# Scattering q and k into their stacked layout in four stages instead of two, with a rearranged opening of the kernel

**Profiler page.** One profiled execution on the slowest core, in us unless ns is written; L12 is line 12 of the kernel. 1 busy time (PEld: TensorE's weight loads), 2 busy tenths in 40 slices (PEclk: granted clock), 3 DMA queues, 4 the chain that ended last, 5 costly groups with the idle time before them and its releaser, 6 DMA issues. The chain is left out here.

```text
span 372.9 us, 6236 instructions; the slowest of 8 cores (364.8 to 372.9 us)
## 1 busy us (share of the span) xinstructions
PE 327.1 (88%) x2328; PEld 181.4 (49%) x2351; DVE 217.2 (58%) x622; ACT 142.3 (38%) x294; POOL 78.7 (21%) x155
## 2 busy tenths in 40 slices
PE   1998999898899999889989996797887899989994
PEld 0553566464564334254544432244643355567873
DVE  7426863578446444368886854486772876164433
ACT  0631766213334212155133311142432177737540
POOL 7344876200110000040001010105233212310001
PEclk9999999989999999999999999696999999989998
DMA  7340001994000000036000000000004000000000
GB/s 184 114 117 3 3 7 44 336 306 167 0 0 1 2 0 0 0 103 216 3 2 0 0 2 0 1 0 0 2 0 127 2 2 5 3 0 2 0 0 14
DMA packets 7282, 16.47 MB, mean 44 GB/s; under 512 B 1294, under 2 KB 5438, under 8 KB 6741
## 3 DMA queue, kind: packets, MB, share of 16 engines
q0 software_dynamic: 1856, 11.75, 10.0%
q1 hardware_dynamic: 5107, 4.26, 4.4%
q10 hardware_dynamic: 290, 0.07, 0.1%
HBM read 13.12 MB, written 0.13 MB: 36 GB/s over the span
## 5 line engine op out<-in xcount | busy, mean ns | idle before, releaser
L534 PE MATMUL PS<-CB 128*128 128x512 bf16 x192 | 51.5, 396 | 5.4 <-PEq L323 2.5
L522 POOL TENSOR_TENSOR small<-small 128x2 f32<-128x2 f32 (+1 forms) x22 | 15.2, 703 | 170.4 <-DVE small L499 103.6
L976 ACT ACTIVATE PR<-PS 128x512 f32<-128x512 f32 x64 | 37.5, 596 | 18.4 <-PE PS L962 11.4
L534 PEld LDWEIGHTS PS<-CB 128*128 128x128 bf16 x203 | 20.2, 101 | 25.5 <-issue 9.4
L903 DVE TENSOR_REDUCE MX<-PS 128x1 f32<-128x512 f32 x32 | 21.1, 688 | 12.1 <-PE PS L880 11.5
L896 DVE CUSTOM_DVE_ANT_0 MASKED<-PS,CB 128x256 bf16<-128x256 f32 (+1 forms) x64 | 21.1, 388 | 8.3 <-PE PS L876 4.3
L1435 ACT ACTIVATE PR<-PS 128x512 f32<-128x512 f32 x23 | 13.6, 597 | 32.2 <-PE PS L1391 32.1
L1195 DVE TENSOR_TENSOR PR<-PS,CF 128x512 f32<-128x512 f32 x32 | 20.1, 682 | 4.9 <-PE PS L1119 4.9
L544 PE MATMUL PS<-CF,A 128*128 128x128 f32 x34 | 8.6, 334 | 15.9 <-DVE A L511 15.6
L1590 DVE TENSOR_TENSOR PR<-PR,PS 128x512 f32<-128x512 f32 x17 | 10.9, 684 | 17.4 <-PE PS L1525 17.4
L1569 ACT ACTIVATE PR<-PS,b1g,wall_L 128x256 f32<-128x256 f32 x34 | 16.8, 562 | 9.4 <-DVE PR L1590 8.6
(11 more groups left out here) (286 smaller groups left out, 643.8 us busy)
## 6 DMA issues: line engine op xcount, KB each, us to landing
into_L<-in_inL POOLq DMA_DIRECT2D x1, 2176.0 KB, 22.3
EARLY<-in_downL POOLq DMA_DIRECT2D x1, 2176.0 KB, 13.4
EARLY<-in_inL POOLq DMA_DIRECT2D x1, 1792.0 KB, 7.7
into_L<-in_inL POOLq DMA_DIRECT2D x1, 1152.0 KB, 13.6
QK_A<-BIG SPq DMA_DIRECT2D x8, 128.0 KB
wall_L<-in_wL SPq DMA_DIRECT2D x1, 905.5 KB, 9.6
EARLY<-in_downL POOLq DMA_DIRECT2D x1, 896.0 KB, 9.8
wall_L<-in_wL POOLq DMA_DIRECT2D x1, 707.0 KB, 5.7
```

The source lines that it names most:

```text
L522: g.tensor_tensor(small[:, factor, ts], small[:, var, ts], small[:, 7, ts], ALU.pow).then_inc(S("norm_rstd"), 1)
L534: pe.matmul(bank(b), cb("ident"), cb("mask_k"), start=True, stop=True, skip_group_check=True)
L976: act.activation(PR[:, n % 8, :], bank(3 + n % 2), ACT.Exp, scale=SCALE).then_inc(S(a + ".exp"), 1)
```

**Old kernel.**

| | before |
|---|---|
| time, median of 2 runs | 389.92 us (389.71 to 390.13) |
| time of the profiled execution | 374.73 us |
| its span on the slowest core (core 2) | 372.9 us (all cores 364.8 to 372.9) |
| TensorE matmul busy | 327.1 us (88%) |
| VectorE / ScalarE / GpSimd busy | 217.2 / 142.3 / 78.7 us |
| granted TensorE clock, mean over the cores | 0.968 to 0.977 |
| 16 DMA engines busy, 13 to 28 us | 0.41 (105 GB/s) |

**Task.**

```python
def _swa(xn, Wqkv, bqkv, Wp, bp):          # "a", inside layer 0
    qkv = xn @ Wqkv + bqkv
    q, k, v = jnp.split(qkv, 3, axis=-1)
    ...
    scores = jnp.einsum('bhnre,bhnse->bhnrs', qb, kc) / np.float32(np.sqrt(E))
    ...
    scores = jnp.where(mask[None, None], scores, jnp.float32(-1e+30))
    attn = jax.nn.softmax(scores, axis=-1)
    out = jnp.einsum('bhnrs,bhnse->bhnre', attn, vc)
    ...
def _linattn(xn, Wqkv, bqkv, Wo, bo):      # "s", the same xn
    ...
    q = jax.nn.elu(q * np.float32(E ** (-0.5))) + np.float32(1.0001)
    k = jax.nn.elu(k) + np.float32(1.0001)
    ...
def _L3_attn_ref(inputs, wq, bq, wk, bk, wv, bv, wo, bo):   # "f"
    q = _split_heads(inputs @ wq + bq)
    k = _split_heads(inputs @ wk + bk)
    v = _split_heads(inputs @ wv + bv)
    logits = jnp.einsum('bhqd,bhkd->bhqk', q, k) * scale
    attn = jax.nn.softmax(logits, axis=-1)
    out = jnp.einsum('bhqk,bhkd->bhqd', attn, v)
    ...
x = L0_attn_x
x = x + _L0_attn_ref(_layernorm(x, axis=-1), L0_attn_g1, ...)
...
x = x + _L3_attn_ref(_layernorm(x, axis=-1), L3_attn_wq, ...)
x = x + _L3_ffn_ref(_layernorm(x, axis=-1), ...)
```

**Patch.**

`HEAD_ORDER` puts heads 0 to 7 on the first 64 partitions of q and k and heads 8 to 15 on the others. Each scattering DMA is cut in two by heads, which makes 24 of them for each attention, in four stages of a half of the tokens by a half of the heads; the scores wait for the stage that they read (`HEADS_COME`). SyncE issues four of the six pairs of parts, ScalarE the other two, GpSimd none. The float32 copy of q and k (`L691`) is gone, and `rest` takes its difference from PSUM. In the opening, q and k of both halves come ahead of the values, "s" makes q and k of all 512 tokens at once in banks 6 and 7, V_A is set by VectorE, half of the zero fill of `QK_A` is moved to ScalarE, ScalarE's table is loaded early, TensorE first runs 8 bf16 matmuls on zeros (`WARM["x"]`), and the second `keep_warm` waits for `.r`. The zero fill of partitions 96 and up, for "f", is moved from layer 2 to the end of "a".

```diff
@@ -64,7 +64,9 @@
 L3_PER_EXPERT = 4
-HEAD_ORDER = np.array([h * E + e for e in range(E) for h in range(H)])
+HEAD_HALVES = 2
+HPH = H // HEAD_HALVES
+HEAD_ORDER = np.array([(HPH * part + h) * E + e for part in range(HEAD_HALVES) for e in range(E) for h in range(HPH)])
 class Wall:
@@ -296,7 +298,7 @@
         ONCE = {n: ctx.enter_context(nc.semaphore(n)) for n in
                 ["x_in", "own_in", "ident_in", "cf_in", "cb_in", "rows_in", "ones_in", "half_ready",
-                 "v_ready", "zero_a", "wall_L0_first", "out_done"]
+                 "v_ready", "va_ready", "zero_a", "m_zero", "wall_L0_first", "out_done"]
                 + ["wall_" + n for n in ("L0", "L1", "L2", "L3")]
                 + ["experts_" + n for n in MOE]}
         phase = {}
@@ -525,7 +527,7 @@
-        WARM = {"n0m": 11, "n0f": 9, "n1": 13, "n1f": 10, "n2": 5, "n2f": 12, "n3": 12, "n3f": 6, "a.s1": 8, "f.s1": 24,
+        WARM = {"x": 8, "n0m": 11, "n0f": 9, "n1": 13, "n1f": 10, "n2": 5, "n2f": 12, "n3": 12, "n3f": 6, "a.s1": 8, "f.s1": 24,
                 "lead": 1, "s.ot": 4, "l.ot": 4, "f.ot": 2, "l.turn": 16, "g.back": 24, "spk": 2,
                 "L3.ct": 1, "L3.weights": 3}
@@ -599,9 +601,6 @@
             def heads(hf):
                 wait_norm(pe, FROM[a], hf + (3 if a == "l" else 1))
                 for i in makes(a, hf):
-                    if a == "s":
-                        pe.wait_ge(S("a.p0"), count("a", hf, i))
                     own = a == "f" and i == 0
                     if own:
                         pe.wait_ge(S("f.own"), 1)
@@ -643,15 +642,21 @@
                 gate_row(1)
                 values_of(1)
             else:
+                if a == "s":
+                    for i in range(2):
+                        pe.matmul(bank(6 + i), w(lay, a + ("_wq", "_wk")[i]), NTT[:, :], start=True, stop=True
+                                  ).then_inc(S("s.qk"), 1)
+                else:
+                    for hf in range(HALVES):
+                        heads(hf)
                 for hf in range(HALVES):
-                    heads(hf)
                     values_of(hf)
         def vector_v(v, a, hf):
             v.wait_ge(S(a + ".v"), hf + 1)
             if a in ("a", "s"):
-                v.wait_ge(S("v_ready"), 2 if a == "a" else 4)
+                v.wait_ge(S("va_ready" if a == "a" else "v_ready"), 2)
             v.tensor_copy(V[a][:, TPH * hf:TPH * (hf + 1), :, 0:E],
                           hbank(4 + hf).rearrange("p (t h e) -> p t h e", t=TPH, h=H)
                           ).then_inc(S(a + ".v_in"), 1)
@@ -665,9 +670,6 @@
                                    ).then_inc(S("l.gate_sig"), 1)
             def made(hf):
-                if a == "s":
-                    act.wait_ge(S("a.p2"), both("a", 1))
                 for i in makes(a, hf):
                     n = count(a, hf, i)
                     dst, e, src = (T0, T1)[i][:, half(hf)], (T2, T3)[i][:, half(hf)], hbank(2 * i + hf)
@@ -677,20 +679,22 @@
                         act.activation(e, dst, ACT.Exp).then_inc(S("l.e"), 1)
                         act.wait_ge(S("l.e"), n)
                         act.activation(dst, dst, ACT.Relu).then_inc(S("l.relu"), 1)
-                    elif a == "s":
-                        act.wait_ge(S("s.qk"), n)
-                        if i == 0:
-                            act.wait_ge(S("s.bias"), 1)
-                            bias = vec[:, 2:3]
-                        act.activation(e, src, ACT.Exp, bias=bias, scale=SCALE if i == 0 else 1.0
-                                       ).then_inc(S("s.e"), 1)
-                        act.activation(dst, src, ACT.Relu, bias=bias, scale=SCALE if i == 0 else 1.0
-                                       ).then_inc(S("s.relu"), 1)
                     else:
                         act.wait_ge(S(a + ".qk"), n)
-                        act.activation(dst, src, ACT.Identity, bias=bias).then_inc(S(a + ".f"), 1)
                         act.activation(parts_of(a, i, 0)[:, half(hf)], src, ACT.Identity, bias=bias
                                        ).then_inc(S(a + ".p0"), 1)
+            def made_s(i):
+                act.wait_ge(S("a.p2"), both("a", 1))
+                act.wait_ge(S("s.qk"), i + 1)
+                if i == 0:
+                    act.wait_ge(S("s.bias"), 1)
+                bias, scale = (vec[:, 2:3], SCALE) if i == 0 else (w(lay, "s_bk"), 1.0)
+                act.activation((T2, T3)[i][:, :], bank(6 + i), ACT.Exp, bias=bias, scale=scale
+                               ).then_inc(S("s.e"), 1)
+                act.activation((T0, T1)[i][:, :], bank(6 + i), ACT.Relu, bias=bias, scale=scale
+                               ).then_inc(S("s.relu"), 1)
             if a == "l":
                 for hf in range(HALVES):
@@ -700,11 +704,14 @@
                     for j in range(2):
                         act.activation(spread_queries(hf, j), queries(hf), ACT.Copy, scale=only(j)
                                        ).then_inc(S("l.spread_too"), 1)
+            elif a == "s":
+                for i in range(2):
+                    made_s(i)
             else:
                 for hf in range(HALVES):
                     made(hf)
-                    if a != "s":
-                        second_parts(act, a, hf)
+                    second_parts(act, a, hf)
+                    stack(act, a, STAGES[a][1:] if hf else STAGES[a][:1], BY_OTHERS)
         def queries(hf):
@@ -727,10 +734,11 @@
         def rest(eng, a, hf):
             for i in makes(a, hf):
-                src, left = ((T0, T2), (T1, T3))[i]
                 eng.wait_ge(S(a + ".p0"), count(a, hf, i))
-                eng.tensor_tensor(left[:, half(hf)], src[:, half(hf)], parts_of(a, i, 0)[:, half(hf)], ALU.subtract
-                                  ).then_inc(S(a + ".r"), 1)
+                eng.scalar_tensor_tensor(out=(T2, T3)[i][:, half(hf)], in0=hbank(2 * i + hf),
+                                         scalar=w(LAYER[a], a + ("_bq", "_bk")[i]),
+                                         in1=parts_of(a, i, 0)[:, half(hf)], op0=ALU.add, op1=ALU.subtract
+                                         ).then_inc(S(a + ".r"), 1)
         def third_parts(eng, a, hf):
             for i in makes(a, hf):
@@ -744,9 +752,9 @@
             def elu(hf, i):
                 dst, e = (T0, T1)[i][:, half(hf)], (T2, T3)[i][:, half(hf)]
-                g.wait_ge(S("s.e"), count("s", hf, i))
+                g.wait_ge(S("s.e"), i + 1)
                 chain(g.tensor_scalar(e, e, 1.0, LINEAR["s"][0], ALU.min, ALU.add))
-                g.wait_ge(S("s.relu"), count("s", hf, i))
+                g.wait_ge(S("s.relu"), i + 1)
                 g.tensor_tensor(dst, e, dst, ALU.add).then_inc(S("s.f"), 1)
             if step < 4:
@@ -810,33 +818,41 @@
             else:
                 for hf in range(HALVES):
                     rest(v, a, hf)
+                    third_parts(v, a, hf)
+                for hf in range(HALVES):
                     vector_v(v, a, hf)
-                    third_parts(v, a, hf)
-        BY_SYNC, BY_GPSIMD = (0, 1, 4, 5), (2, 3)
-        def stack(eng, a, hf, groups):
-            c = half(hf)
-            if a == "a" and hf == 0:
-                eng.wait_ge(S("zero_a"), 2)
-            for g in groups:
-                q, k = Q_PARTS[g], K_PARTS[g]
-                for part in sorted({q, k} if a != "f" or hf else {k}):
-                    eng.wait_ge(S(a + f".p{part}"), both(a, hf))
-                to = QK[a][stacked_rows(g), :, :, c]
-                parts = all_parts(a)[:, q:3 + k + 1:3 + k - q, c]
-                if a == "f" and hf == 0:
-                    to, parts = KS[a][stacked_rows(g), :, c], parts_of(a, 1, k)[:, c]
-                eng.dma_start(to, parts).then_inc(S(a + f".stacked{hf}" + ("" if groups is BY_SYNC else "_too")), 16)
-        def wait_stacked(eng, a, hf):
-            eng.wait_ge(S(a + f".stacked{hf}"), 16 * len(BY_SYNC))
-            eng.wait_ge(S(a + f".stacked{hf}_too"), 16 * len(BY_GPSIMD))
+        BY_SYNC, BY_OTHERS = (0, 1, 4, 5), (2, 3)
+        STAGES = {"a": ((0, 0), (0, 1), (1, 0), (1, 1)), "f": ((0, 0), (1, 0), (0, 1), (1, 1))}
+        def stack(eng, a, stages, groups):
+            for hf, part in stages:
+                c, heads = half(hf), slice(HPH * part, HPH * (part + 1))
+                of = slice(HPH * E * part, HPH * E * (part + 1))
+                if a == "a" and hf == 0:
+                    eng.wait_ge(S("zero_a"), 2)
+                for g in groups:
+                    q, k = Q_PARTS[g], K_PARTS[g]
+                    for n in sorted({q, k} if a != "f" or hf else {k}):
+                        eng.wait_ge(S(a + f".p{n}"), both(a, hf))
+                    to = QK[a][stacked_rows(g), heads, :, c]
+                    parts = all_parts(a)[of, q:3 + k + 1:3 + k - q, c]
+                    if a == "f" and hf == 0:
+                        to, parts = KS[a][stacked_rows(g), heads, c], parts_of(a, 1, k)[of, c]
```

(69 more changed lines are left out.)

**Forecast.** The prediction took TensorE at its lower clock to bound the opening (-9.4 us) and the scattering to bound ahead of the last attention (-2 us). Together -11.4 us, less a little for scores that wait, gave 379 us, range 375 to 385.

**After the run.** Run time went down by 3.0%.

The changed kernel is faster by 3.0%: the ratio of its time to that of the kernel before is 0.970, with a 95% interval of 0.965 to 0.976. Its median is 376.59 us in 11 runs (364.53 to 407.71), that of the kernel before 383.44 us in 10 (375.46 to 390.72); the profiled execution took 363.62 us against 374.73, and the span of the slowest core fell from 372.9 to 361.7 us. The medians do not compare, since in 8 of the 11 executions of the changed kernel one or both dies ran at a lower clock and made them longer; the ratio goes by undisturbed ones, which take 375.5 to 378.3 us before and 364.5 to 365.7 us after.

A forecast was written before the change was run, and what follows sets the result against it.

The forecast's parts named there:

- The moved zero fill of GpSimd is off the path: Layer 2: moving GpSimd's zero fill out of it was claimed to be off the path; no gain was counted for it.
- If the higher speed holds from the start: Opening: TensorE at its higher clock cuts 16.2 us to 9.5 and constant matmuls by 1.4; with table load, -9.4 us.
- The burst of 8 matmuls at the start: Opening: 8 new bf16 matmuls run while x is awaited; before, TensorE's speed rose just after such a burst.
- The scattering would allow this: Opening: first of four stages landed by about 17 us, SyncE done near 22, first maxima written near 23.5.
- The last attention, -2 us from DMAs of half the size ahead of the first scores: Ahead of the last attention: scattering bounds; half-size DMAs land in 2.5 us for 4.2, with a shorter split chain: -2 us.
- The other side: Opening: clock falls back in gaps, 8 us of gain go, doubled DMA issues hold up first maxima; 391 us.

**Why the prediction was wrong in its time and in two steps, though the ratio fits.**

The forecast was 379 us from 389.92, a ratio of 0.972; the measured ratio is 0.970 (0.965 to 0.976). The time itself missed: the quickest three executions of the changed kernel take 364.5 to 365.7 us, below the forecast range of 375 to 385. The 389.92 it started from were two executions (389.71 and 390.13 us), 3% or more above the quickest four of the same kernel (375.5 to 378.3), and the profiled execution beside them took 374.73. That the ratio fits is luck, as two errors cancel: the opening gave far less than forecast, and a zero fill that was put at nothing gave much of what was missing.

- **The measured cause has three parts.** In the median of the cores the output is issued 9.15 us earlier: the opening gives 3.5 us, the zero fill that left layer 2 3.75, the shorter wait ahead of the last attention 1.85. The slowest core gained 11.2 us.
- **"The moved zero fill of GpSimd is off the path": wrong; the term was put at nothing and is 3.75 us, the largest of the three.** GpSimd's memset of 3.51 us started 0.02 us after VectorE's pair of products that scales the second half of a norm, which TensorE awaited; the pair took 3.68 us, and 0.60 without the fill, and TensorE's wait for it was 2.32 us against 0.49. The 16 matmuls behind it took 5.34 us instead of 3.93, and the stretch took 16.45 us against 12.7. The fill moved alone in the kernel before gave a ratio of 0.990 (0.982 to 0.997); put back into the changed kernel it restored the stretch to 16.55 us. The prediction looked at whether anything waits for the fill, not at whom it holds up. The Trainium skill's page "SBUF — State Buffer", section "Who interferes with whom", says that VectorE and GpSimd share a pair of ports that one instruction holds to its end, and that a `tensor_scalar` can be of the kind that takes it. The trace agrees in its effect, with 3.68 us beside 3.51.
- **"If the higher speed holds from the start", -9.4 us for the opening: it did not hold, and the term was 3.5 us in the median of the cores (6.6 between the two slowest cores).** Three things are in it. First, the size was worked out from the slowest core of the profile, where the q, k and v matmuls ran at half speed until the constant ones; four of the eight cores of the same execution had sped up by 17 us and reached the scores at 23.8 to 24.0 us, so there was less to gain. Second, on three cores of the changed kernel the speed was not there at the start: the first eight matmuls took 3.6 us, against 1.95 on the others. Third, the change itself broke the chain on four of the other cores: ScalarE issued DMAs between the parts it makes (1.65 us), VectorE's copy of V_A came late, TensorE waited 0.95 to 1.45 us, and then fell to half speed (granted clock 0.50 to 0.51 from 17 to 23 us on three of them, that is the 1.2 GHz level, and 0.72 on the fourth; 1.00 on the other four cores). With the issues given to GpSimd the first scores came at 18.75 us instead of 21.5, and no core later than 21.2, where the kernel before has 29.6 and 30.2 on its two slowest: with that wait gone, the opening of the last core to come is 9.0 us shorter, near the 9.4 that was forecast. The burst of 8 matmuls at the start, on which the forecast put its weight, brings nothing while ScalarE issues: without it the first scores came at 20.8 us. What does bring something is the early start (table load and zero fills moved): alone in the kernel before it made the first scores 2.3 us earlier on the quickest and 2.5 on the slowest core. The remaining 1 us of the 3.5 no run isolated. "TensorE: Matmul & The Clock Gate" of the Trainium skill, section "What's actually happening", has the lower clock as the default that recent activity lifts; the fall behind the 1.45 us wait fits that.
- **"The scattering would allow this": right.** With two stages instead of four the first scores of the first attention came at 20.9 us, no later.
- **The last attention, -2 us from DMAs of half the size ahead of the first scores: right in size, 1.85 us.** With two stages the stretch took 12.15 us instead of 9.6, so the stages are worth 2.55, and 0.7 of it is lost to something else in the change that no run isolated. How long a halved DMA takes to land, by which the forecast reasoned, the trace of the changed kernel does not give.
- **The other side (the speed falls back in gaps, twice as many DMA issues hold up the maxima, 391 us):** the fall happened on half of the cores, but behind a wait and late, and it cost part of a gain instead of making a loss. The doubled issues held up nothing that shows: from the first scores to the `tanh` of layer 2 it is 217.8 us, against 218.5 before.

Left open: why the early speed-up strikes some cores and not others. In the kernel before, TensorE worked almost without a pause from 10.4 us, and sped up at 16.4 to 16.8 us on four cores, at about 21 and 25 us on two, and on the last two only within the constant matmuls that begin at 26.6 us. Open too is whether the burst would be worth something once ScalarE issues nothing in the opening.

**What to carry to other kernels.**

Work "off the path" on GpSimd is off the path only if VectorE has nothing urgent to do beside it: look in the timeline for a VectorE instruction that lasts about as long as a GpSimd one. An engine that makes the operands should not also issue their DMAs while its next operands are awaited; it cost 1.65 us here at the issue and 2.75 us at the first scores, though ahead of the last attention the same swap of the issuer lost 0.65 us, and the times of the whole kernels (ratios 0.968 and 0.970) do not tell the two apart. And a term read from the slowest core of one execution is no measure of a stage whose speed differs from core to core: look at all cores before it is summed.

**What was not expected of the hardware.**

- A memset of GpSimd on 32 partitions held two small VectorE products of 128x128 float32 for its whole length (3.68 us beside 3.51).
- TensorE stayed at half speed through 16 us of float32 matmuls almost without gaps (10.4 to 26.5 us) on two of the eight cores of the kernel before, and sped up after 6 us of the same matmuls on four others. The granted clock read 1.00 on both (10 to 26 us), so only the durations tell it.
- A wait of 0.95 to 1.45 us in the middle of fast matmuls was followed, within 2 us of its end, by half speed on four of the eight cores of the changed kernel; of the other four, which kept their speed, three had no wait there and one waited 0.49 us, after 0.71 us for a DMA just before.
